# Writing and loading the third and fourth pair of heads first, and 13 filler matmuls for 16, in an attention and feed-forward kernel

## The chip, the cores and the metric

The kernel runs on the 8 cores of one Trainium2 chip, and no core talks to another. Each takes one sequence of 512 tokens by 128 channels. The metric is the device time of the slowest core in microseconds.

## The reference, cut to what matters

```
x = x + attention(layernorm(x))      # 16 heads of 8 channels, softmax(q k^T / sqrt(8) + bias(distance)) v, then Wo
x = x + ffn(layernorm(x))            # r * (relu(k)^2 Wv), r = sigmoid(xr Wr), k = xk Wk
xr = mu_r * x + (1 - mu_r) * x_prev  # x_prev: the token before
xk = mu_k * x + (1 - mu_k) * x_prev
```

The bias depends on the distance of two tokens alone: 32 buckets by 16 heads.

## The kernel before, in words

**Precision.** q and k are split into three bf16 parts each (`parts`: high, mid, low). Six products of parts, the slots, give the score. So a head's 8 channels become 48 rows (`QK_ROWS`) of `q_stack` and `k_stack`, and a pair of heads 96. A head's bias is a row of `bias_line`; one load with overlapping rows spreads it over 128 partitions as `bias_tab` (for the maxima), and another spreads three parts of a short band of it as `band_tab` (for the exponentials).

**Two passes over the scores.** The 16 heads are 8 pairs. For each pair there are 8 tiles of 128 queries by 512 keys. TensorE scores a tile (`max_scores`, L554), and VectorE adds the bias and takes the row maxima (`maximum`, L1020). GpSimd splits the 8 maxima of a pair (`split_shift`, L1221 and L1222), TensorE transposes them, and they become two more rows of `q_stack`. For the first two pairs and the last, ScalarE or VectorE places them directly. For the pairs between, ScalarE copies them (L809), and SyncE issues a small transfer that places them (`load_shift`, L460). Then TensorE scores the other way round with the shift and the bias inside (`exp_scores`, L607 and L614), ScalarE exponentiates (L826), and TensorE multiplies by v (`p_v`, L642). Four heads are a group.

**The order** is written out by hand in ticks. A tick is one tile of maxima; tick 16 is the first of the third pair, tick 24 that of the fourth, tick 32 that of the fifth. Exponentials of pair 2 (the third) begin at tick 30. TensorE holds two score tiles, so it runs at most two ticks ahead of VectorE. Each engine takes its instructions in order, and so does SyncE, which issues nearly all transfers (L447 to L480 and so on).

**Where the stacks come from.** The first two pairs are built on the core itself: selection matmuls copy rows into the stacks. For the other six, the parts of channels 32 to 127 are written to DRAM, each channel once per slot (`write_image`, L447: three writes for k, three for q), and read back pair by pair as stacks (`load_stacks`, L452 and L455), with the pair's bias table (`load_tab`, L431). In the kernel before, no stack is read before all six writes have landed. `load_band` (L437) reads the band of the first 4 heads, and later that of the other 12.

**Weights.** wq and wk come early. The other five matrices are one transfer (L472), followed by `bo` and a padded copy of wo (L479, L480); v's projection, GpSimd's preparation of the feed-forward weights (L1229 to L1232) and others wait for all three.

**The end.** The last group is normalised and projected (L652), the residual is added, and a second layer norm runs on VectorE and ScalarE. Its last step writes `zn` (L991), which TensorE transposes (L780). Between the projection and these transposes TensorE runs `WARM_FFN` matmuls that nobody reads (the fillers, L515).

Of the kernel before, what the change touches and what calls it, by code (L numbers as in the profile page):

```python
# [12 lines left out]
ALU = mybir.AluOpType  # L13
# [34 lines left out]
FIRST_CHANNELS = FIRST_HEADS * HD  # L48

# [54 lines left out]
WARM_START, WARM_NORM, WARM_STACKS, WARM_FIRST_TILE, WARM_FFN = 8, 6, 2, 2, 16  # L104
# [101 lines left out]
def attention_ffn_program(nc, x, weights, wo_padded, columns, bo_row, rel_bias, onehot, fconst, bconst, qconst,  # L206
                          select_bits, y):
    ctx = ExitStack()
    with ctx:
# [100 lines left out]
        wqk_loaded, col_loaded, rest_loaded = sem("wqk_loaded"), sem("col_loaded"), sem("rest_loaded")  # L310
# [22 lines left out]
        qk_mid, qk_low = sem("qk_mid"), sem("qk_low")  # L333
        image_written = [sem("q_image_written"), sem("k_image_written")]
# [94 lines left out]
        def _(sp):  # L429
# [11 lines left out]
            def write_image(part, t):  # L441
# [4 lines left out]
                rows = image[t][FIRST_HEADS:].rearrange("h (d s) t -> (h d) s t", s=SLOTS)  # L446
                sp.dma_start(rows[:, slots[0]:slots[-1] + 1:apart, :],  # L447
                             parts[FIRST_CHANNELS:P, t, part, :].unsqueeze(1).broadcast_to(
                                 [P - FIRST_CHANNELS, len(slots), LEN])).then_inc(image_written[t], 16)

            def load_stacks(p):
                sp.dma_start(k_stack[0:MAX_ROWS, p, :], image[1][2 * p:2 * p + 2].rearrange("a r t -> (a r) t")  # L452
                             ).then_inc(stacks_loaded[p], 16)
                for a in range(2):
                    sp.dma_start(q_stack[QK_ROWS * a:QK_ROWS * (a + 1), 2 * p + a, :], image[0][2 * p + a]  # L455
                                 ).then_inc(stacks_loaded[p], 16)
# [826 lines left out]
```

## Time and profile before

| | |
|---|---|
| time, median of 3 runs | 97.32 us (97.04 to 98.28) |
| the profiled execution's own time | 97.78 us |
| its span, slowest core (core 4) | 96.0 us |
| spans of cores 0 to 7 | 92.0, 93.7, 93.8, 95.4, 96.0, 94.2, 93.7, 91.9 us |
| busy share on core 4 | TensorE 90%, VectorE 73%, ScalarE 62%, GpSimd 29% |
| moved by DMA on core 4 | 6.36 MB |

The time is that of the slowest core. The profiled execution's time is its longest span and 1.78 us around it. The spans of the cores, which run the same program, differ by 4.1 us.

### The profile page before, as it was taken

How to read it: one execution, taken by the hardware profiler on the slowest of the kernel's cores; microseconds unless marked ns; L12 is line 12 of the kernel's file. 1: busy time of each engine (PE TensorE's matmuls, PEld its weight loads, DVE VectorE, ACT ScalarE, POOL GpSimd, SP SyncE). 2: the span in 40 equal slices, each digit the busy share in tenths (PEclk: the TensorE clock that was granted, in tenths of full speed). 3: DMA queues.
4: the chain of work that ended last, by engine and by line, in shares of the span. 5: the costliest groups of instructions: out<-in, count | busy, mean ns of one | idle time of the engine just before them, and what ended most of it. 6: DMA issues, size and time to landing. Idle time of an engine off the chain costs nothing.

```text
span 96.0 us, 3018 instructions; the slowest of 8 cores (91.9 to 96.0 us)
## 1 busy us (share of the span) xinstructions
PE 86.0 (90%) x1235; PEld 50.4 (53%) x1235; DVE 70.2 (73%) x212; ACT 59.1 (62%) x92; POOL 28.1 (29%) x59
## 2 busy tenths in 40 slices
PE   6999899999992399999999899998999999998940
PEld 2244743355431146548744477544676697954930
DVE  4686289988770688898999989999953603885670
ACT  1484764575688047947899479896578771057720
POOL 7998779948610000101001510012210130000000
PEclk9999999999999958999999999999999999999997
DMA  1845788783365991006052050000000000000003
GB/s 23 190 125 143 73 177 281 83 235 81 81 47 113 218 176 16 7 15 124 6 100 48 27 111 7 2 7 5 0 7 0 0 7 0 0 0 0 7 0 109
DMA packets 8588, 6.36 MB, mean 66 GB/s; under 512 B 2653, under 2 KB 8286, under 8 KB 8574
## 3 DMA queue, kind: packets, MB, share of 16 engines
q1 hardware_dynamic: 8238, 5.97, 30.7%
q8 instruction: 10, 0.16, 0.7%
q10 hardware_dynamic: 336, 0.20, 0.7%
q14 instruction: 4, 0.03, 0.1%
HBM read 4.66 MB, written 1.48 MB: 64 GB/s over the span
## 4 chain that ended last, share of the span: by engine, by line
PE 54%; DVE 19%; DMA 15%; SPq 4%; issue 2%; ACT 1%; POOL 0%; DVEq 0%; ACTq 0%
DVE ps_max L1020 12%; PE ps_out L642 9%; PE ps_max L554 9%; PE ps_exp L607 9%; DMA q_image<-parts 8%; DMA bias_tab<-bias_line_dram 7%; PE ps_max L515 7%; PE ps_out L515 4%; PE ps_exp L614 4%; PE ps_max L652 2%; PE ps_max L786 2%; PE ps_exp L652 2%; SPq L447 2%; PE ps_misc L642 2%; DVE maxes L1020 1%
## 5 line engine op out<-in xcount | busy, mean ns | idle before, releaser
L1020 DVE CUSTOM_DVE_ANT_0 ps_max<-ps_max,bias_tab 128x512 f32<-128x512 f32 x64 | 42.8, 710 | 7.7 <-DMA bias_tab<-bias_line_dram 3.9
L826 ACT ACTIVATE probs<-ps_exp 128x1024 f32<-128x1024 f32 x32 | 32.6, 1023 | 14.8 <-PE ps_exp L614 14.5
L554 PE MATMUL ps_max<-k_stack,q_stack 96*32 96x512 bf16 x256 | 28.5, 398 | 4.6 <-DVE maxes L1020 4.1
L607 PE MATMUL ps_exp<-q_stack,k_stack 116*32 116x512 bf16 x256 | 27.6, 391 | 0.0
L614 PE MATMUL ps_exp<-band_tab,bc_bits 96*32 96x128 bf16 (+4 forms) x256 | 20.1, 245 | 0.0
L642 PE MATMUL ps_out<-probs,v_sb 128*32 128x256 f32 (+1 forms) x200 | 18.5, 405 | 0.0
L554 PEld LDWEIGHTS ps_max<-k_stack,q_stack 96*32 96x32 bf16 x256 | 8.0, 96 | 17.1 <-DVE maxes L1020 11.9
L614 PEld LDWEIGHTS ps_exp<-band_tab,bc_bits 96*32 96x32 bf16 x256 | 9.9, 100 | 3.6 <-issue 0.4
L1221 POOL CAST shift_parts<-maxes 128x8 bf16<-128x8 f32 x8 | 1.5, 189 | 33.9 <-issue 26.3
L607 PEld LDWEIGHTS ps_exp<-q_stack,k_stack 116*32 116x32 bf16 x256 | 9.8, 98 | 2.9 <-DMA q_stack<-shift_rows 0.8
L1020 DVE DVE_READ_ACCUMULATOR2_ANT maxes<- 128x1 f32 x64 | 9.0, 141 | 0.0
L642 PEld LDWEIGHTS ps_out<-probs,v_sb 128*32 128x32 f32 x200 | 7.1, 110 | 1.7
L1242 POOL TENSOR_TENSOR o_t<-o_t,inverse_wide 128x512 f32<-128x512 f32 x3 | 3.8, 1278 | 11.7 <-DVE inverse_wide L1041 11.7
L515 PE MATMUL ps_max<-warm 128*64 128x512 bf16 x14 | 6.4, 634 | 1.0 <-DVE warm L1046 1.0
L905 ACT ACTIVATE k_stack<-bc_bits,k_scale 20x512 bf16<-20x512 bf16 x8 | 5.6, 713 | 0.2
L833 ACT ACTIVATE log_variance<-moments,eps_col 128x2 f32<-128x2 f32 x4 | 1.2, 296 | 7.3 <-DVE moments L971 7.2
L1208 POOL COPY bias_tab<-near_bias 128x768 bf16<-128x768 bf16 x6 | 5.0, 874 | 0.0
L531 PE MATMUL ps_exp<-parts,sel_bits 128*32 128x128 bf16 (+2 forms) x54 | 4.2, 308 | 0.0
L515 PEld LDWEIGHTS ps_max<-warm 128*64 128x64 bf16 x14 | 2.1, 166 | 3.5 <-issue 2.5
L1029 DVE STREAM_TRANSPOSE sums_t<-ps_misc 128x256 f32<-128x256 f32 x1 | 0.5, 450 | 4.5 <-PE ps_misc L642 4.5
L515 PE MATMUL ps_out<-warm 128*64 128x512 bf16 x16 | 3.6, 381 | 0.0
L882 ACT ACTIVATE q_stack<-ps_exp 96x384 bf16<-96x384 f32 (+1 forms) x4 | 2.2, 539 | 2.1 <-PE ps_exp L531 2.1
(138 smaller groups left out, 115.9 us busy)
## 6 DMA issues: line engine op xcount, KB each, us to landing
bias_tab<-bias_line_dram SPq DMA_DIRECT2D x8, 128.0 KB, 5.1
k_stack<-k_image SPq DMA_DIRECT2D x6, 96.0 KB, 2.5
q_stack<-q_image SPq DMA_DIRECT2D x12, 48.0 KB, 2.4
band_tab<-band_line_dram SPq DMA_DIRECT2D x3, 180.0 KB, 6.9
w_sb<-weights SPq DMA_DIRECT2D x1, 320.0 KB
q_stack<-qconst SPq DMA_DIRECT2D x2, 144.0 KB
k_image<-parts SPq DMA_DIRECT2D x1, 288.0 KB, 4.6
q_image<-parts SPq DMA_DIRECT2D x1, 288.0 KB, 5.7
```

The source lines that it names most:

```text
L515: pe.matmul(bank[0:P // 2, :], warm[:, :], warm[:, :].unsqueeze(1).broadcast_to([P, 2 * LEN // P, P // 2]), start=True, stop=True)
L531: mm = pe.matmul(bank[c * CHUNK:(c + 1) * CHUNK, cols], selection(SEL_Q + ((part * FIRST_PAIRS + p) * 2 + a) * MAX_ROWS, c), parts[:, 0, p ...
L554: mm = pe.matmul(ps_max[n % 2][c * CHUNK:(c + 1) * CHUNK, :], q_stack[0:MAX_ROWS, 2 * p + a, first:first + CHUNK], k_stack[0:MAX_ROWS, p, ...
L607: pe.matmul(ps_exp[e % 2][c * CHUNK:(c + 1) * CHUNK, a, :], k_stack[0:EXP_ROWS, p, first:first + CHUNK], q_stack[0:EXP_ROWS, 2 * p + a, :] ...
L614: mm = pe.matmul(ps_exp[e % 2][c * CHUNK:(c + 1) * CHUNK, a, kb * P:kb * P + width], bits(slice(0, PARTS * CHUNK), BC_CHUNK, CHUNK), band, ...
L642: mm = pe.matmul(bank[32 * j:32 * j + 32, first:end], v_sb[:, kb, GH * g + j, :], probs[g % 2][:, j // 2, j % 2, kb, first:end], start=kb ...
L652: mm = pe.matmul(proj_banks(half)[:, n, 0:DIM], o_t[g][:, blk * P:(blk + 1) * P], wo_pad[:, g, :], start=g == 0, stop=g == LAST)
L826: nc.scalar.activation(probs[g % 2][:, p % 2, :, kb, :], ps_exp[e % 2][:, :, :], ACT.Exp).then_inc(exped, 1)
L905: nc.scalar.activation(k_stack[MAX_ROWS:EXP_ROWS, p, :], bits(slice(MAX_ROWS, EXP_ROWS), BC_KEYS, LEN), ACT.Copy, scale=k_scale[MAX_ROWS:E ...
L1020: nc.vector.tensor_tensor_reduce(ps_max[n % 2][:, :], ps_max[n % 2][:, :], window, 1.0, -3.0e38, ALU.add, ALU.max, maxes[p % 2][:, a, qb:q ...
L1208: nc.gpsimd.tensor_copy(tab, near).then_inc(late_tab_filled, 1)
L1242: nc.gpsimd.tensor_tensor(o_t[g][:, :], o_t[g][:, :], inverse_wide[:, :], ALU.mult).then_inc(o_normed, 1)
```

## The change

The six writes of channels 32 to 127 become twelve: channels 32 to 63 (pairs 2 and 3) first, with semaphores of their own, then channels 64 to 127. The band's parts are stored in DRAM ahead of the first image write instead of behind three of them. The k stack of pair 2 is loaded as soon as its part of the k image has landed, then its q stacks and table, then all of pair 3. The remaining writes, the band of the other 12 heads, wo padded and the three feed-forward matrices follow. wv and wo are still loaded early, with `bo`. GpSimd prepares the feed-forward weights after the fourth pair's split, and no longer after the first. `WARM_FFN` is 13 for 16.

```diff
-WARM_START, WARM_NORM, WARM_STACKS, WARM_FIRST_TILE, WARM_FFN = 8, 6, 2, 2, 16
+WARM_START, WARM_NORM, WARM_STACKS, WARM_FIRST_TILE, WARM_FFN = 8, 6, 2, 2, 13
...
-            sp.dma_start(w_sb[:, 2:7, :], weights[:, 2:7, :]).then_inc(rest_loaded, 16)
             sp.wait_ge(line_stored, 16)
             load_tab(0)
+            sp.dma_start(w_sb[:, WV:WO + 1, :], weights[:, WV:WO + 1, :]).then_inc(wv_loaded, 16)
+            sp.dma_start(bo_sb[:, :], bo_row).then_inc(wv_loaded, 16)
...
-            sp.dma_start(bo_sb[:, :], bo_row).then_inc(rest_loaded, 16)
-            sp.dma_start(wo_pad[:, :, :], wo_padded).then_inc(rest_loaded, 16)
-            for part in range(PARTS):
-                write_image(part, 1)
             sp.wait_ge(band_split, PARTS)
             sp.dma_start(band_line_dram.rearrange("c h m -> h c m"), band_parts[:, :, :]).then_inc(band_stored, 16)
+            for part in range(PARTS):
+                write_image(part, 1, FIRST_CHANNELS, NEXT_CHANNELS, next_image_written)
             load_tab(1)
             for part in range(PARTS):
-                write_image(part, 0)
+                write_image(part, 0, FIRST_CHANNELS, NEXT_CHANNELS, next_image_written)
             sp.wait_ge(band_stored, 16)
             load_band(0, GH)
+            sp.wait_ge(next_image_written[1], 16 * PARTS)
+            load_k_stack(FIRST_PAIRS)
+            sp.wait_ge(next_image_written[0], 16 * PARTS)
+            load_q_stacks(FIRST_PAIRS)
+            load_tab(FIRST_PAIRS)
+            load_k_stack(FIRST_PAIRS + 1)
+            load_q_stacks(FIRST_PAIRS + 1)
+            load_tab(FIRST_PAIRS + 1)
+            for t in (1, 0):
+                for part in range(PARTS):
+                    write_image(part, t, NEXT_CHANNELS, P, image_written)
+            load_band(GH, HEADS)
+            sp.dma_start(wo_pad[:, :, :], wo_padded).then_inc(wo_loaded, 16)
+            sp.dma_start(w_sb[:, FR:FV + 1, :], weights[:, FR:FV + 1, :]).then_inc(ffn_loaded, 16)
             for t in range(2):
                 sp.wait_ge(image_written[t], 16 * PARTS)
-            for p in range(FIRST_PAIRS, FIRST_PAIRS + 2):
-                load_stacks(p)
-                load_tab(p)
-                if p == FIRST_PAIRS:
-                    load_band(GH, HEADS)
...
             for p in range(1, PAIRS):
                 split_shift(p)
+                if p == 3:
+                    prepare_ffn_weights()
```

## Rows read from the trace of the kernel before

**Rows 1.** Spans of the cores and TensorE's mean granted clock.
```profile
core 3: 95.4 us, clock 0.976
core 4: 96.0 us, clock 0.975
core 5: 94.2 us, clock 1.000
...
core 7: 91.9 us, clock 1.000
```

**Rows 2.** VectorE at tick 16, cores 7, 5, 3, 4: start, us, instruction, [idle before].
```profile
28.84 0.70 DVE L1020 CUSTOM_DVE_ANT_0 ps_max<-ps_max,bias_tab 128x512 f32<-128x512 f32 x1
...
31.18 0.70 DVE L1020 CUSTOM_DVE_ANT_0 ps_max<-ps_max,bias_tab 128x512 f32<-128x512 f32 x1 [2.45 <-DMA bias_tab<-bias_line_dram]
...
31.40 0.70 DVE L1020 CUSTOM_DVE_ANT_0 ps_max<-ps_max,bias_tab 128x512 f32<-128x512 f32 x1 [3.13 <-DMA bias_tab<-bias_line_dram]
...
32.00 0.70 DVE L1020 CUSTOM_DVE_ANT_0 ps_max<-ps_max,bias_tab 128x512 f32<-128x512 f32 x1 [3.88 <-DMA bias_tab<-bias_line_dram]
```

**Rows 3.** The chain that ended last, core 4: start, us, what.
```profile
16.26 7.60 DMA q_image<-parts
...
25.17 6.80 DMA bias_tab<-bias_line_dram
```

**Rows 4.** Windows of core 4, then core 5: busy us by engine, granted clock, DMA.
```profile
32.00:36.00 4.00, 3.16 (x40) 1.43 (x43) 3.64 (x11) 1.02 (x1) 0.00 (x0) 0.65 0.96 185
...
32.00:36.00 4.00, 3.73 (x68) 1.48 (x70) 4.00 (x13) 2.05 (x3) 0.00 (x0) 1.00 0.96 211
```

**Rows 5.** SyncE's queue on core 4 in order of time: its DMA issues.
```profile
15.24 1.61 SPq L447 DMA_DIRECT2D q_image<-parts  x3
18.57 1.33 SPq L437 DMA_DIRECT2D band_tab<-band_line_dram  x3
...
24.24 0.89 SPq L455 DMA_DIRECT2D q_stack<-q_image  x2
...
25.64 1.49 SPq L437 DMA_DIRECT2D band_tab<-band_line_dram  x3
```

**Rows 6.** Time from issue to landing, core 4: tiles q_image, then bias_tab.
```profile
DMA to landing us min/median/max: 1.9/2.5/7.6
...
DMA to landing us min/median/max: 3.2/5.1/6.8
```

**Rows 7.** TensorE on core 7 at the first exponential's scores.
```profile
25.30 0.40 PE L607 MATMUL ps_exp<-q_stack,k_stack 116*32 116x512 bf16 x4 [0.32 <-DMA band_tab<-band_line_dram]
```

**Rows 8.** Windows: core 4 twice, core 7; last columns DMA share and GB/s.
```profile
11.00:37.00 26.00, 22.32 (x305) 11.07 (x307) 19.29 (x56) 15.29 (x28) 12.06 (x24) 0.93 0.72 143
...
28.00:31.00 3.00, 1.31 (x31) 0.66 (x20) 0.11 (x2) 2.81 (x5) 0.39 (x2) 1.00 0.69 95
...
24.00:31.00 7.00, 6.36 (x112) 3.22 (x111) 6.01 (x19) 5.35 (x9) 2.11 (x4) 1.00 1.05 212
```

**Rows 9.** Core 7: the first shift's issue, and who waits for shift transfers until 50 us.
```profile
36.72 0.76 SPq L460 DMA_DIRECT2D q_stack<-shift_rows  x1
...
PEld ps_exp L607 <- DMA q_stack<-shift_rows: 0.5, 2, 0.3
```

**Rows 10.** GpSimd on core 4: one step of the weights' preparation, and the splits' waits.
```profile
22.45 0.62 POOL L1230 TENSOR_SCALAR mixed_w<-w_sb,col_sb 128x128 f32<-128x128 f32 x1
...
POOL shift_parts L1221 <- issue: 26.3, 4, 9.7
```

**Rows 11.** The timeline of core 4 around the second norm's transposes.
```profile
83.93 3.64 PE L515 MATMUL ps_out<-warm 128*64 128x512 bf16 x16
...
86.15 1.28 ACT L930 ACT_TABLE_LOAD   x1
...
86.51 0.60 DVE L991 TENSOR_SCALAR zn<-x,moments,rstd 128x128 f32<-128x128 f32 x2
...
87.50 0.70 PE L780 MATMUL ps_exp<-fc_sb,zn 128*128 128x128 f32 x4
88.04 0.66 ACT L934 ACTIVATE z_t<-ps_exp 128x256 f32<-128x256 f32 x2 [0.60 <-PE ps_exp L780]
```

More of the change, by code:

```diff
@@ L48 @@
 FIRST_CHANNELS = FIRST_HEADS * HD
+NEXT_CHANNELS = 2 * FIRST_CHANNELS
 def bucket_first(k):
@@ L309, in attention_ffn_program @@
         rb_loaded, fc_loaded, bc_loaded = sem("rb_loaded"), sem("fc_loaded"), sem("bc_loaded")
-        wqk_loaded, col_loaded, rest_loaded = sem("wqk_loaded"), sem("col_loaded"), sem("rest_loaded")
+        wqk_loaded, col_loaded, wv_loaded = sem("wqk_loaded"), sem("col_loaded"), sem("wv_loaded")
+        ffn_loaded, wo_loaded = sem("ffn_loaded"), sem("wo_loaded")
         line_projected, const_projected = sem("line_projected"), sem("const_projected")
@@ L333, in attention_ffn_program @@
         qk_mid, qk_low = sem("qk_mid"), sem("qk_low")
+        next_image_written = [sem("next_q_image_written"), sem("next_k_image_written")]
         image_written = [sem("q_image_written"), sem("k_image_written")]
@@ L439, in load_band, with write_image @@
                         [[1, CHUNK], [BAND_LINE, end - first], [1, BAND]])).then_inc(band_loaded[int(first > 0)], 16)
-            def write_image(part, t):
+            def write_image(part, t, first, end, written):
                 sp.wait_ge((qk_high, qk_mid, qk_low)[part], K_PIECES if t else len(PIECES))
@@ L445, in write_image, with load_k_stack, load_q_stacks @@
                 apart = slots[1] - slots[0] if len(slots) > 1 else 1
-                rows = image[t][FIRST_HEADS:].rearrange("h (d s) t -> (h d) s t", s=SLOTS)
+                rows = image[t][first // HD:end // HD].rearrange("h (d s) t -> (h d) s t", s=SLOTS)
                 sp.dma_start(rows[:, slots[0]:slots[-1] + 1:apart, :],
-                             parts[FIRST_CHANNELS:P, t, part, :].unsqueeze(1).broadcast_to(
-                                 [P - FIRST_CHANNELS, len(slots), LEN])).then_inc(image_written[t], 16)
-            def load_stacks(p):
+                             parts[first:end, t, part, :].unsqueeze(1).broadcast_to(
+                                 [end - first, len(slots), LEN])).then_inc(written[t], 16)
+            def load_k_stack(p):
                 sp.dma_start(k_stack[0:MAX_ROWS, p, :], image[1][2 * p:2 * p + 2].rearrange("a r t -> (a r) t")
                              ).then_inc(stacks_loaded[p], 16)
+            def load_q_stacks(p):
                 for a in range(2):
@@ L752, in _ @@
                     pe.wait_ge(shift_placed, 2 * len(DIRECT_PAIRS))
+                    pe.wait_ge(wo_loaded, 16)
                     pe.wait_ge(o_normed, LAST - 1)
@@ L1226, in _ @@
             split_shift(0)
-            pool.wait_ge(rest_loaded, 16 * 3)
-            link(nc.gpsimd.tensor_scalar(mu_less[:, :], col_sb[:, 3:5], -1.0, 1.0, ALU.mult, ALU.add))
-            nc.gpsimd.tensor_scalar(mixed_w[:, 0, :], w_sb[:, FK, :], col_sb[:, 4:5], None, ALU.mult)
-            nc.gpsimd.tensor_scalar(mixed_w[:, 1, :], w_sb[:, FK, :], mu_less[:, 1:2], None, ALU.mult)
-            nc.gpsimd.tensor_scalar(w_sb[:, FV, :], w_sb[:, FV, :], 0.5, None, ALU.mult).then_inc(ffn_weights_ready, 1)
             pool.wait_ge(proj_bias_ready, 1)
@@ L1242, in multiply_inverse, with prepare_ffn_weights @@
                 nc.gpsimd.tensor_tensor(o_t[g][:, :], o_t[g][:, :], inverse_wide[:, :], ALU.mult).then_inc(o_normed, 1)
+            def prepare_ffn_weights():
+                pool.wait_ge(ffn_loaded, 16)
+                link(nc.gpsimd.tensor_scalar(mu_less[:, :], col_sb[:, 3:5], -1.0, 1.0, ALU.mult, ALU.add))
+                nc.gpsimd.tensor_scalar(mixed_w[:, 0, :], w_sb[:, FK, :], col_sb[:, 4:5], None, ALU.mult)
+                nc.gpsimd.tensor_scalar(mixed_w[:, 1, :], w_sb[:, FK, :], mu_less[:, 1:2], None, ALU.mult)
+                nc.gpsimd.tensor_scalar(w_sb[:, FV, :], w_sb[:, FV, :], 0.5, None, ALU.mult).then_inc(ffn_weights_ready, 1)
             for p in range(1, PAIRS):
                 split_shift(p)
+                if p == 3:
+                    prepare_ffn_weights()
                 if p % 2 == 0 and p >= 4:
```

5 lines of the change are left out of this document (3 added, 2 removed).

## The prediction

> **What bounds the kernel now.** I began with the spans of the cores, since the time is that of the slowest: the same program takes 91.9 us on core 7 and 96.0 on core 4 [rows 1]. A difference between cores without a difference in work has to be a wait. VectorE's timeline shows where. On core 4 it stands still for 3.88 us before tick 16, the first maximum of the third pair, and the releaser is the load of that pair's bias table; on core 3 it is 3.13, on core 5 2.45, on core 7 nothing [rows 2]. Now subtract: span minus the start of tick 16 is 91.9 - 28.84 = 63.1 on core 7, 94.2 - 31.18 = 63.0 on core 5, and 95.4 - 31.40 = 64.0 on core 3 and 96.0 - 32.00 = 64.0 on core 4 [rows 1, 2]. So from tick 16 on every core needs 63.0 us, and one more where the stall was longest. That one is TensorE's clock: after the stall it was granted 0.65 on core 4 in 32 to 36 us, the level of 1.2 GHz for most of that stretch, while core 5, after its shorter stall, kept 1.00, that is 2.4 GHz [rows 4]. The span is therefore the start of tick 16, plus 63.0, plus 1.0 if the stall is 3.1 us or more.
>
> The chain says what tick 16 waits for on core 4: the last write of the q image is issued at 16.26 and lands 7.60 later at 23.9; only then are the stacks and the table issued, the table at 25.17, and it takes another 6.80 [rows 3]. Everything behind tick 16 is bound by TensorE and VectorE in turn and isn't touched until the end.
>
> **Part 1, the images in two steps.** Six writes carried 576 KB for k and 576 KB for q (96 channels, 6 slots, 1 KB each). The first step now carries a third, 192 and 192 KB. Its issues can't come earlier, since they wait for the parts themselves: q's last would start at 16.3 and end at 16.85 as now [rows 5]. What falls is the queue ahead of it, which also loses 256 KB of padded wo and 192 KB of feed-forward weights. The next issues are the band of 4 heads (1.33 us, [rows 5]; its wait for the stored band goes, as that store is issued some 4 us earlier), so SyncE is free at 18.2. The k stack goes out by 18.7. The landing of q's small writes isn't in the trace. Transfers to and from that image took 1.9 to 7.6 us [rows 6], which bounds it from both sides; a saving beyond the short end is excluded, because it was found in a queue that was nearly empty. I take 3.5, nearer the short end, since of the bytes that stood ahead of it (1305 KB issued from 11.6 us up to it) 537 KB stay. That gives 20.4; two q stacks cost 0.89 [rows 5], so the table of pair 2 is issued at about 21.3. A table's landing took 3.2 to 6.8 us with a median of 5.1 [rows 6]; with 5.1 it is there at 26.4. VectorE could start tick 16 at 32.00 - 3.88 = 28.1 [rows 2]. There are 1.7 us to spare. With both short ends it lands at 23.4; with both long ends at 16.9 + 7.6 + 0.9 + 6.8 = 32.2, where it lands now. The stall goes in the likeliest case: **-3.9 us at tick 16 of core 4, and -1.0 for the clock.**
>
> By the Trainium skill (DMA: Bandwidth & Descriptors, section "Anatomy of one DMA — SWDGE (gpsimd) path"), a transfer costs about 2.0 us whatever its size, mostly the receipt at its target, so that small writes hardly gain; with that figure as the landing, an estimate from that page, the table would be there at about 25 us, and the sum would be the same. The rows of this case say the same in their short end, 1.9 us, and they decide.
>
> **Part 2, the early band and table.** On core 7, which has no stall at tick 16, that tick still starts 0.7 us later than core 4 could, partly because the first exponential waits for its band, 0.32 us at TensorE [rows 7]. With the band's store ahead of the k image that wait should go. All cores then reach tick 16 at about 28.1 to 28.4; I take 28.2. Below nothing there is little to find: before tick 16 the engines are busy.
>
> **Part 3, the pairs behind.** Pair 3 is issued from 21.7 to 23.5 and needed at tick 24. Ticks go by at about 0.73 us, so that is 28.2 + 5.9 = 34. Cover: 10 us. If it went, the cost would be the lateness itself. What follows in the queue is new there: 768 KB of images, 540 KB of band, 256 KB of wo, 192 KB of weights, then pair 4 (320 KB), which SyncE issues once the images have landed. The total is what is moved now by 37 us, plus the 448 KB that move from before 11 us to behind. From 21.3 on these are 2396 KB with pair 3. At the 143 GB/s that core 4 had over 11 to 37 us, waits included, they take 16.8 us, to 38.1; at the 212 of a full queue on core 7 11.3 us, to 32.6; at the 95 of core 4's slowest stretch 25.2 us, to 46.5 [rows 8]. I take 14 us, to 35.3, nearer to the full queue, since this queue will be full. The band of the other 12 heads is ahead of the weights and needed at tick 30, at about 38.1; pair 4 at tick 32, at 28.2 + 11.7 = 39.9. Both are covered, by 3 us and more.
>
> The tight one is the first shift transfer, of 4 KB. On core 7 SyncE issued it at 36.72, 7.9 us behind tick 16, and although the queue was empty TensorE waited up to 0.3 us for it [rows 9]. In the new kernel it goes out at 28.2 + 7.9 = 36.1 and has no slack: whatever is queued then is paid at once. By the 14 us above the queue is empty 0.8 us before. I cost it at nothing, with bounds of 0 and 38.1 - 36.1 = 2.0 us.
>
> **Part 4, GpSimd.** The preparation moves behind the fourth pair's split. Its four instructions are under 2.2 us (0.62 for one of the two larger, [rows 10]), and the splits that come before a wait have up to 9.7 and in the mean 26.3 / 4 = 6.6 us of idle time ahead of them [rows 10], so the next split isn't late. Nothing, and nothing if the cover shrinks to 3 us. What waits behind it on GpSimd is only that split; the weights are needed 45 us later. v's projection at tick 6 needs wv, still issued near 8.3: nothing. The waits for wo come 35 us after its landing: nothing.
>
> **Part 5, three fillers less.** A filler takes 3.64 / 16 = 0.23 us, so the 13 end 0.67 us earlier, at 86.8 instead of 87.5 [rows 11]. But the transposes need zn: VectorE writes its first two blocks from 86.51 to 87.11 [rows 11]. The second transpose can thus start at 87.1 to 87.2, and the two, which now end about 0.45 after their start, at about 87.6, instead of ScalarE's copy starting at 88.04. ScalarE's table load ends at 86.15 + 1.28 = 87.43 and doesn't hold it [rows 11]. **-0.4 us**; bounds 0 and -0.67.
>
> **The sum.** 28.2 + 63.0 - 0.4 = 90.8 us of span, and 97.78 - 96.0 = 1.8 around it: **92.6 us**. That is 5.2 below the profiled execution, which was 0.46 above the median of the three runs; against that median it is 4.7, or 4.9%.
>
> **The rivals.**
>
> A. The table of pair 2 still lands late. For it speaks that all cores now write and read DRAM in the same stretch, and the long end above. With a landing at 29 to 30.5 tick 16 slips by 0.8 to 2.3: 93.4 to 94.9 us. Against it are 1.7 us of slack on the slowest core. Chance 0.16.
>
> B. The backlog of the deferred transfers meets the first shift or pair 4. 0.5 to 2.0 us: 93.1 to 94.6. For it is the missing slack of the shift [rows 9]. The Trainium skill (same page, "Queues, rings and completion order") has each engine consume one queue's descriptors in ring order, which would make that 4 KB pay the whole backlog; that the shift is waited for even in an empty queue fits, though no row shows a loaded one. Chance 0.15.
>
> C. The gain stays within 2%: the landings aren't set by this core's own bytes but by eight cores at the same memory, so that q's small writes land near 24 as now, and only the band no longer competes with the table. Tick 16 then starts near 31, at 63.0 more 94.0 of span and 95.4 with the fillers' gain. That is also the case in which the change doesn't do what it says. Chance 0.08.
>
> D. Slower: the deferred 1756 KB hold back pair 4, since SyncE stands at the images' semaphore and issues nothing else. No row before pays that. It is slower than now from the point at which pair 4 lands later than 39.9 + 4.7 = 44.6, which asks for 2396 KB at under 103 GB/s from 21.3 on; by over 2% at 46.5, at the 95 GB/s of the slowest stretch [rows 8], where it gives 92.6 + 6.6 = 99.2. A stretch of 3 us had that rate, no longer one did. Chance 0.03.
>
> E. TensorE's clock falls in the feed-forward stage, because the fillers end before the transposes can start. The row that speaks of it is core 5's: the clock stayed at 2.4 GHz after a stall of 2.45 us at VectorE [rows 2, 4], and the new gap is 0.3 us. The Trainium skill (TensorE: Matmul & The Clock Gate, "Part 1: The HAM clock gate (the "warmup" mystery)") ties the clock to how busy the engine has been, which agrees. It would cost 1 us as on core 4, so 93.6 us: inside the range, chance 0.02.
>
> **How the numbers follow.** The forecast holds with 0.56, and its own range is 91.8 to 93.1. With A, B and E it is faster by over 2% (below 95.4; 2% is about what a measurement of this kernel can tell from no change) with 0.89. C gives 0.08 to the same, D 0.03 to slower. The range has to hold 0.8: from 91.7 to 94.9 it takes in the forecast, E, and most of A and B.
>
> **What would show each step.** VectorE's idle time before tick 16 under 0.3 us on all cores, its start at 28.1 to 28.4, and spans within 0.5 us of each other. The table of pair 2 issued near 21.3 and landed by 27. No wait of TensorE for the band at tick 11 or tick 30; waits for shifts of 0.3 us as before, where 1 us would mean B. A granted clock of 1.00 from 28 to 40 on every core. ScalarE's copy of `zn` 0.4 us nearer to the end of the projection. I am wrong if the table's issue stays near 25 us (C), or if tick 16 is on time and ticks 24 to 34 are not (B or D).

## The result

| | before | after |
|---|---|---|
| time, median | 97.69 us (97.04 to 98.28, 4 runs) | 93.27 us (93.23 to 94.35, 4 runs) |
| profiled execution | 97.78 us | 93.27 us |
| its longest span | 96.0 us (core 4) | 91.1 us (core 6) |
| around the span | 1.78 us | 2.17 us |

The ratio after to before is 0.9575, with an interval of 0.9476 to 0.9674: faster. Ratios leave disturbed executions out (four of the six of the repeat below), so here and below they need not be the quotient of two medians.

Spans of the cores, as in [rows 1]. Before, equal programs differed by 4.1 us; now all eight lie between 90.1 and 91.1.

```profile
core 1: 91.0 us, clock 1.000
...
core 3: 90.1 us, clock 1.000
...
core 6: 91.1 us, clock 1.000
```

VectorE at tick 16, as in [rows 2], on cores 6 and 1 of the changed kernel. Neither row has a bracket at its end: no idle time before it. On core 4 the same tick moved from 32.00 to 27.55; of these 4.45 us 0.64 are a tick 0 that happened to start earlier (14.98 for 15.62), and 3.8 are the stall.

```profile
28.42 0.70 DVE L1036 CUSTOM_DVE_ANT_0 ps_max<-ps_max,bias_tab 128x512 f32<-128x512 f32 x1
...
27.38 0.70 DVE L1036 CUSTOM_DVE_ANT_0 ps_max<-ps_max,bias_tab 128x512 f32<-128x512 f32 x1
```

SyncE's queue on core 6 (start, us, issues), which answers [rows 5]. SyncE is through with the q writes at 16.28 (before, 15.24 + 1.61 = 16.85); the k stack follows at 17.81 and pair 2's table at 20.61, where [rows 3] had 25.17.

```profile
14.26 2.02 SPq L450 DMA_DIRECT2D q_image<-parts  x3
16.51 1.25 SPq L440 DMA_DIRECT2D band_tab<-band_line_dram  x3
17.81 0.43 SPq L455 DMA_DIRECT2D k_stack<-k_image  x1
19.70 0.86 SPq L460 DMA_DIRECT2D q_stack<-q_image  x2
20.61 0.43 SPq L434 DMA_DIRECT2D bias_tab<-bias_line_dram  x1
```

What these transfers took from issue to landing on core 6 (KB, us), which answers [rows 3, 6]: the q writes of the first step, then the table.

```profile
q_image<-parts SPq DMA_DIRECT2D x1, 96.0 KB, 4.7
q_image<-parts SPq DMA_DIRECT2D x1, 64.0 KB, 3.8
q_image<-parts SPq DMA_DIRECT2D x1, 32.0 KB, 3.7
...
bias_tab<-bias_line_dram SPq DMA_DIRECT2D x1, 128.0 KB, 5.2
```

The table is there at 20.61 + 5.2 = 25.8, 2.6 us ahead of tick 16. The wait of [rows 7] for the band is gone.

Waits for shift transfers, as in [rows 9] (total us, times, longest): core 6, then core 1.

```profile
PEld ps_exp L622 <- DMA q_stack<-shift_rows: 0.9, 3, 0.4
...
PEld ps_exp L622 <- DMA q_stack<-shift_rows: 1.7, 3, 1.2
```

The same stretch in windows, columns as in [rows 4]: core 1, then core 6. While core 1's shift is under way the DMA engines are at 0.89 of their time and TensorE works 1.15 us of 2.00; on core 6 they are at 0.23 and TensorE is full.

```profile
36.00:38.00 2.00, 1.15 (x24) 0.37 (x16) 1.99 (x7) 1.02 (x1) 0.00 (x0) 1.00 0.89 169
...
36.00:38.00 2.00, 2.00 (x44) 0.70 (x36) 2.00 (x7) 1.04 (x3) 0.00 (x0) 1.00 0.23 29
```

The end of core 6, which answers [rows 11]. From the fillers' start to ScalarE's first `z_t` it is 83.28 - 79.61 = 3.67 us; before, 88.04 - 83.93 = 4.11.

```profile
79.61 2.99 PE L530 MATMUL ps_out<-warm 128*64 128x512 bf16 x13
...
82.19 0.60 DVE L1007 TENSOR_SCALAR zn<-x,moments,rstd 128x128 f32<-128x128 f32 x2
82.68 1.20 PE L796 MATMUL ps_exp<-fc_sb,zn 128*128 128x128 f32 x4
...
83.28 0.39 ACT L950 ACTIVATE z_t<-ps_exp 128x256 f32<-128x256 f32 x1 [0.16 <-PE ps_exp L796]
```

GpSimd on core 6, against [rows 10]: the preparation stands behind the fourth split, and the next split still waits 3.47 us for VectorE. The cover held.

```profile
39.92 0.19 POOL L1237 CAST shift_parts<-maxes 128x8 bf16<-128x8 f32 x1 [5.54 <-issue]
...
40.77 0.62 POOL L1258 TENSOR_SCALAR mixed_w<-w_sb,col_sb 128x128 f32<-128x128 f32 x1
...
45.95 0.19 POOL L1237 CAST shift_parts<-maxes 128x8 bf16<-128x8 f32 x1 [3.47 <-DVE maxes L1036]
```

### The profile page after: what moved, and what is told of

The parts are those of the page before. It is cut to its first block, busy times and chain, and to the rows that moved or that the text cites. A ratio compares the mean times of both kernels' runs of the same rounds, so it can differ in the third digit from the quotient of the medians.

```text
span 91.0 us, 3020 instructions; the slowest of 8 cores (90.1 to 91.1 us)
## 1 busy us (share of the span) xinstructions
PE 82.4 (91%) x1232; PEld 48.3 (53%) x1232; DVE 70.8 (78%) x212; ACT 59.0 (65%) x92; POOL 28.0 (31%) x59
## 3 DMA queue, kind: packets, MB, share of 16 engines
HBM read 4.66 MB, written 1.48 MB: 68 GB/s over the span
## 4 chain that ended last, share of the span: by engine, by line
PE 51%; DVE 32%; DMA 6%; ACT 4%; issue 3%; DVEq 0%; POOL 0%
DVE ps_max L1036 16%; PE ps_max L569 9%; PE ps_out L657 8%; PE ps_exp L622 8%; DMA q_stack<-shift_rows 3%; PE ps_exp L629 3%; PE ps_exp L546 3%; DMA x_in<-x 3%; PE ps_max L667 2%; ACT probs L842 2%; PE ps_max L802 2%; DVE xn L1007 2%; DVE maxes L1036 2%; PE ps_misc L657 2%; PE ps_out L750 2%
## 5 line engine op out<-in xcount | busy, mean ns | idle before, releaser
L569 PE MATMUL ps_max<-k_stack,q_stack 96*32 96x512 bf16 x256 | 27.4, 384 | 1.3 <-DVE maxes L1036 1.0
L622 PE MATMUL ps_exp<-q_stack,k_stack 116*32 116x512 bf16 x256 | 26.8, 381 | 1.0 <-DMA q_stack<-shift_rows 0.9
L629 PE MATMUL ps_exp<-band_tab,bc_bits 96*32 96x128 bf16 (+4 forms) x256 | 19.6, 240 | 0.0
L530 PE MATMUL ps_max<-warm 128*64 128x512 bf16 x14 | 4.8, 503 | 1.0 <-DVE warm L1062 1.0
L1057 DVE STREAM_TRANSPOSE inverse_wide<-inverse_t 128x512 f32<-128x512 f32 (+1 forms) x5 | 3.0, 592 | 0.1
```

Of the source, the lines that this page charges most:

```text
L530: pe.matmul(bank[0:P // 2, :], warm[:, :], warm[:, :].unsqueeze(1).broadcast_to([P, 2 * LEN // P, P // 2]), start=True, stop=True)
L569: mm = pe.matmul(ps_max[n % 2][c * CHUNK:(c + 1) * CHUNK, :], q_stack[0:MAX_ROWS, 2 * p + a, first:first + CHUNK], k_stack[0:MAX_ROWS, p, ...
L622: pe.matmul(ps_exp[e % 2][c * CHUNK:(c + 1) * CHUNK, a, :], k_stack[0:EXP_ROWS, p, first:first + CHUNK], q_stack[0:EXP_ROWS, 2 * p + a, :] ...
L629: mm = pe.matmul(ps_exp[e % 2][c * CHUNK:(c + 1) * CHUNK, a, kb * P:kb * P + width], bits(slice(0, PARTS * CHUNK), BC_CHUNK, CHUNK), band, ...
L1057: nc.vector.transpose(inverse_wide[:, b.start * QUAD:b.stop * QUAD], inverse_t[:, b].unsqueeze(2).broadcast_to([P, b.stop - b.start, QUAD] ...
```

## The experiments

Two questions were open. Which of the parts of the change took the stall away: the split of the image writes, the late weights, or the early band? And what does the first shift transfer pay for the transfers deferred to it? Edits are against the kernel before or the changed one, as named.

### The split and the weights apart

**Late weights without the split.** Against the kernel before: weights and padded wo go behind pair 3, the six image writes stay whole.

```diff
-            sp.dma_start(w_sb[:, 2:7, :], weights[:, 2:7, :]).then_inc(rest_loaded, 16)
+            sp.dma_start(w_sb[:, WV:WO + 1, :], weights[:, WV:WO + 1, :]).then_inc(wv_loaded, 16)
...
-            sp.dma_start(wo_pad[:, :, :], wo_padded).then_inc(rest_loaded, 16)
...
+            sp.dma_start(wo_pad[:, :, :], wo_padded).then_inc(wo_loaded, 16)
+            sp.dma_start(w_sb[:, FR:FV + 1, :], weights[:, FR:FV + 1, :]).then_inc(ffn_loaded, 16)
```

> The kernel before with the late weights of the change alone (wo padded and the feed-forward matrices behind the band of 12 heads, GpSimd's preparation after the fourth pair's split); the six image writes are whole and the fillers are 16. My theory: the images are bound by their own bytes; their landing comes at most 1 us earlier, the stall before tick 16 stays at 2.5 us or more on the slowest core, and the time is 96 to 97. Rival: 448 KB at some 200 GB/s are 2.2 us, and the landing comes earlier by that much: stall under 1.7 us, no fall of the clock, 94.5.

Measured: 96.99 us (96.18 to 97.75, 10 runs), ratio 0.9935 (0.989 to 0.9981). Six of eight cores stall at tick 16, by 0.69 to 2.96 us (its profiled execution took 97.75 us, above the median). VectorE on core 4:

```profile
31.71 0.70 DVE L1023 CUSTOM_DVE_ANT_0 ps_max<-ps_max,bias_tab 128x512 f32<-128x512 f32 x1 [2.96 <-DMA bias_tab<-bias_line_dram]
```

Core 4 issues the q stacks, which wait for the image's landing, at 24.73, against 24.24 in [rows 5]. But its tick 0 is 0.6 us later too (16.25 for 15.62). By the median of the eight cores the q stacks go out at 23.3 and not at 24.3: taking 448 KB out of the queue brought the landing forward by 1.0 us, and the stall stayed on six cores. The time fell by some 0.6%. On no core does TensorE wait for the band, although its store still stands behind the three whole k writes.

**The split without the late weights.** Against the changed kernel: both transfers go back to where they were.

```diff
+            sp.dma_start(w_sb[:, FR:FV + 1, :], weights[:, FR:FV + 1, :]).then_inc(ffn_loaded, 16)
             sp.wait_ge(line_stored, 16)
             load_tab(0)
...
+            sp.dma_start(wo_pad[:, :, :], wo_padded).then_inc(wo_loaded, 16)
             sp.wait_ge(band_split, PARTS)
...
-            sp.dma_start(wo_pad[:, :, :], wo_padded).then_inc(wo_loaded, 16)
-            sp.dma_start(w_sb[:, FR:FV + 1, :], weights[:, FR:FV + 1, :]).then_inc(ffn_loaded, 16)
```

> The changed kernel with the late weights back where they were: the three feed-forward matrices ahead of the first table, wo padded ahead of the band's store. My theory: the split of the writes did it; 448 KB in the queue from 7 to 11 us are gone before q's small writes are issued, the table of pair 2 is issued at most 1 us later, tick 16 isn't late, and the time stays at 93.3 within 0.3. Rival: the weights' leaving is what made room; with them back the table lands 2 us later, tick 16 is late by up to 1.5 us on the slowest core, and the time is 94.8.

Measured: 93.75 us (93.17 to 94.25, 4 runs), ratio 0.9605 (0.9542 to 0.9667). The interval overlaps that of the whole change. One core of eight, core 0, has a rest of the stall:

```profile
27.85 0.70 DVE L1036 CUSTOM_DVE_ANT_0 ps_max<-ps_max,bias_tab 128x512 f32<-128x512 f32 x1 [0.55 <-DMA bias_tab<-bias_line_dram]
```

The q stacks go out at 20.8 by the median of the cores, where the changed kernel has 19.6, which is 1.2 us later and a little more than the 1 us expected; the slack before tick 16 covers that on seven cores. Together the two runs show it: the split of the writes, with the read-back that waits for the first step alone, took the stall away. The late weights bring the landing forward by about 1 us, of which tick 16 needed that 0.55 us on one core.

**The tables first.** Against the kernel before: the tables of pairs 2 and 3 need no image, so SyncE can issue them ahead of its wait.

```diff
             load_band(0, GH)
+            load_tab(FIRST_PAIRS)
+            load_tab(FIRST_PAIRS + 1)
             for t in range(2):
                 sp.wait_ge(image_written[t], 16 * PARTS)
             for p in range(FIRST_PAIRS, FIRST_PAIRS + 2):
                 load_stacks(p)
-                load_tab(p)
```

> The kernel before with one thing moved: the bias tables of pairs 2 and 3 are issued ahead of the wait for the images, not behind it. My theory is that the table, with a landing of 5 us and more, was the last of three transfers, and that the stacks, which then go out at 23.9 and take 2 to 3 us, are there by 27.5: the stall before tick 16 falls from 3.9 to under 0.5 us on every core, spans are near 91.5 and the time near 93.8, without splitting any write. Rival 1: the images themselves were late, so the stacks are too: the wait moves to TensorE's stacks at tick 16 and the time is 96 or more. Rival 2: the 256 KB of tables ahead push the images' landing back by about 1.2 us: 95.

Measured: 97.23 us (96.51 to 98.12, 10 runs), ratio 0.9968 (0.9922 to 1.0013): no gain. The table is on time, and tick 16 of core 4 is late nonetheless, for another transfer: 30.16, with VectorE waiting for TensorE and TensorE for its q stack. The queue, the wait and the tick on core 4:

```profile
19.31 2.38 SPq L431 DMA_DIRECT2D bias_tab<-bias_line_dram  x2
...
22.56 0.89 SPq L455 DMA_DIRECT2D q_stack<-q_image  x2
...
PEld ps_max L555 <- DMA q_stack<-q_image: 3.2, 1, 3.2
...
30.16 0.70 DVE L1021 CUSTOM_DVE_ANT_0 ps_max<-ps_max,bias_tab 128x512 f32<-128x512 f32 x1 [2.86 <-PE ps_max L555]
```

The trace of before named the table because it was issued last. Issued first, it handed its place to the stacks, and on core 3 to the band (1.8 us). What is late at tick 16 is the pair as a whole; a reordering inside it moves the name of the wait and little of the time (from tick 0 to tick 16 core 4 takes 15.35 us, before 16.38).

**The band's store late.** Against the changed kernel: it goes back behind the three k writes.

```diff
-            sp.wait_ge(band_split, PARTS)
-            sp.dma_start(band_line_dram.rearrange("c h m -> h c m"), band_parts[:, :, :]).then_inc(band_stored, 16)
             for part in range(PARTS):
                 write_image(part, 1, FIRST_CHANNELS, NEXT_CHANNELS, next_image_written)
+            sp.wait_ge(band_split, PARTS)
+            sp.dma_start(band_line_dram.rearrange("c h m -> h c m"), band_parts[:, :, :]).then_inc(band_stored, 16)
             load_tab(1)
```

> The changed kernel, but the band's parts are stored behind the three small k writes, as in the kernel before, and not ahead of them. My theory: ahead of it are now 192 KB and not 576, so the band of 4 heads comes at most 1 us later; the first exponential at tick 11 waits for it on few cores, by 0.5 us at most, and the time is within 0.5 us of the changed kernel's. Rival: the early store is what brought tick 16 to the same time on all cores; with it late, tick 16 slips by 0.7 us or more behind tick 0 on several cores.

Measured: 95.09 us (94.21 to 98.26, 4 runs), ratio 0.978 (0.9698 to 0.9863). The part it was made for shows nothing: from tick 0 to tick 16 every core takes 12.57 us, as in the changed kernel, and none waits for the band. With the writes split and the weights late, the store's place is worth nothing up to tick 16. The time is more than the expected 0.5 us from the changed kernel's, and it was lost elsewhere: first-shift waits of 0.8, 1.8, 2.2, 0.4, 1.7, 1.2, 0.3 and 0.3 us on cores 0 to 7. Core 2 shows the whole price: the wait, the DMA share meanwhile, and the clock behind it.

```profile
36.00:38.00 2.00, 1.15 (x24) 0.37 (x16) 1.99 (x7) 1.02 (x1) 0.00 (x0) 1.00 1.09 252
...
39.01 0.40 PE L622 MATMUL ps_exp<-q_stack,k_stack 116*32 116x512 bf16 x4 [1.87 <-DMA q_stack<-shift_rows]
...
40.00:42.00 2.00, 2.00 (x30) 1.62 (x26) 0.71 (x3) 1.49 (x2) 0.99 (x4) 0.50 0.22 46
```

From tick 16 (27.37) to tick 32 (41.91) it needs 14.5 us, where a core without such a wait needs 11.7. So a wait of about 2 us cost 2.8, as the granted clock fell to 0.50, the level of 1.2 GHz. Whether the store's place has a part in these waits isn't shown; the changed kernel has them too, as the repeat below shows.

### The fillers

**Sixteen, and eight.** Against the changed kernel, one number each.

```diff
-WARM_START, WARM_NORM, WARM_STACKS, WARM_FIRST_TILE, WARM_FFN = 8, 6, 2, 2, 13
+WARM_START, WARM_NORM, WARM_STACKS, WARM_FIRST_TILE, WARM_FFN = 8, 6, 2, 2, 16
```

> The changed kernel with 16 fillers again; everything else stays. My theory: the transposes then wait for the fillers once more, ScalarE's first copy of zn starts 4.1 us behind the start of the fillers and no longer 3.67, and the time is 0.4 us above that of the changed kernel (93.7 for 93.3). Rival 1: fillers cost their whole length, 0.67 us. Rival 2: they are hidden behind the norm, and the time stays at 93.3.

> The changed kernel with 8 fillers. My theory: with 13 the transposes already wait for zn and hardly for the fillers; ScalarE's table load ends 0.17 us before its first copy of zn, so at most 0.1 to 0.2 us is left to gain, and TensorE stands idle for 1.2 us, after which its clock stays at 2.4 GHz: the same time within 0.3. Rival 1: 0.25 us more gain per filler, 1.1 us in all. Rival 2: the clock falls to 1.2 GHz in the feed-forward stage, and the time is 1 us or more above.

Measured: 94.79 us (94.05 to 98.0, 6 runs), ratio 0.9694 (0.9629 to 0.9759), with 16; 94.01 us (93.68 to 99.47, 6 runs), ratio 0.9628 (0.9576 to 0.9681), with 8. The end itself is sharper than these. From the fillers' start to the first `z_t` it is 4.11 before, 4.11 with 16, 3.66 with 13 and 3.66 with 8 (medians of the cores); to the output's issue 9.23, 9.23, 8.78 and 8.78. So in these profiles three fillers less give 0.45 us, and five more taken away give nothing: from 13 on, `zn` sets the transposes. Core 0 with 8 fillers:

```profile
79.25 1.91 PE L530 MATMUL ps_out<-warm 128*64 128x512 bf16 x8
...
82.32 1.20 PE L796 MATMUL ps_exp<-fc_sb,zn 128*128 128x128 f32 x4 [1.15 <-DVE zn L1007]
82.91 0.39 ACT L950 ACTIVATE z_t<-ps_exp 128x256 f32<-128x256 f32 x1 [0.16 <-PE ps_exp L796]
...
82.00:84.00 2.00, 1.56 (x7) 1.16 (x8) 1.10 (x5) 1.58 (x4) 0.00 (x0) 1.00 0.00 0
```

In this execution the 1.15 us of idle time cost no clock: it is granted at 1.00 behind it. Of the six executions with 8 fillers two took 97.74 and 99.47 us, and in each of them two cores have a mean clock of 0.90 to 0.92, lower than any core of the other kernels here. There is no trace of these two, so that fewer fillers never cost the clock isn't shown.

### The first shift and what stands ahead of it

**The changed kernel once more**, unaltered, beside the next three.

> The changed kernel unaltered, as the measure for the three that run beside it. Both theories: 93.3 to 93.8 us; on a core whose tick 0 starts early (14.8 us for 15.6) the first shift is waited for by 1 us or more, which eats its lead.

Measured: a median of 95.6 us (93.8 to 96.0, 6 runs), ratio 0.9656 (0.9575 to 0.9737), beside a median of 97.67 of the kernel before. The changed kernel isn't steady: its first four executions lay between 93.23 and 94.35, and of these six only two are below 95.5. The profile is of one of the other four, 95.79 us. It has first-shift waits of 0.4 to 2.2 us, five of eight at 1.4 or more, and its two longest cores, 93.5 and 93.2, are the two that waited 2.2 and 2.0. Core 1 of it behind the wait, where the clock is at 1.2 GHz as on core 2 above:

```profile
40.00:42.00 2.00, 2.00 (x27) 1.48 (x23) 0.76 (x2) 0.98 (x1) 0.55 (x3) 0.50 0.43 65
```

In this one profile the extra time is the shift's wait and the clock behind it. Of the other three there is no trace.

**Weights last.** Against the changed kernel: padded wo and the feed-forward matrices go behind pair 4 and the first shift.

```diff
-            sp.dma_start(wo_pad[:, :, :], wo_padded).then_inc(wo_loaded, 16)
-            sp.dma_start(w_sb[:, FR:FV + 1, :], weights[:, FR:FV + 1, :]).then_inc(ffn_loaded, 16)
...
                 load_shift(p)
+                if p == FIRST_LOADED:
+                    sp.dma_start(wo_pad[:, :, :], wo_padded).then_inc(wo_loaded, 16)
+                    sp.dma_start(w_sb[:, FR:FV + 1, :], weights[:, FR:FV + 1, :]).then_inc(ffn_loaded, 16)
```

> The changed kernel, but wo padded and the feed-forward matrices (448 KB) are issued behind the first shift's transfer and not ahead of pair 4. My theory of the first shift: it goes into SyncE's queue behind what is still to be moved, and these 448 KB are the last of it; without them the queue is empty by 34 us, TensorE's wait for shifts is 0.4 us at most on every core, early cores keep their lead, and the time is 0.2 to 0.5 us under that of the changed kernel beside it. Rival: the wait comes from the transfer's own latency or from other cores at the memory; it stays where it is 1 us or more, and the time doesn't move.

> The kernel with the 448 KB behind the first shift once more, beside the next one. Waits for shifts of 0.5 us at most on every core, ticks 16 to 32 in 11.7 us, and 93.1 to 93.7 us. Its slowest core is the one whose tick 0 is latest.

Measured: 93.63 us (93.12 to 94.49, 6 runs), ratio 0.9595 (0.9542 to 0.9648); the second time 93.39 us (93.2 to 93.75, 6 runs), ratio 0.9638 (0.961 to 0.9665). In the first profile no core waits over 0.4 us for its first shift, and ticks 16 to 32 take 11.7 us on all eight. In the second, six cores wait 0.3 and two 1.2 and 1.3. Both of these started early (tick 0 at 14.90 and 15.01), so they had that time to give. Core 7 of the second:

```profile
PEld ps_exp L623 <- DMA q_stack<-shift_rows: 1.5, 2, 1.3
...
36.00:38.00 2.00, 1.25 (x24) 0.37 (x16) 2.00 (x8) 1.02 (x1) 0.00 (x0) 1.00 0.82 97
```

Against core 1 of the first, which waits 0.4 us at most:

```profile
36.00:38.00 2.00, 1.96 (x45) 0.92 (x41) 2.00 (x8) 1.02 (x1) 0.00 (x0) 1.00 0.38 91
```

I counted cores whose first shift was waited for by 0.8 us or more. Where the weights are issued ahead of pair 4 (the changed kernel twice, 16 fillers, 8 fillers, band's store late) it is 18 of 40, or 12 of 32 without the repeat; with them early 1 of 8; with them last 2 of 16 (and none of 8 in the last run of this part, which has them last too).

The same 40 cores show when it happens. The first shift is issued about 7.9 us behind tick 16, so its time follows the core's tick 0, while the loads ahead of it land when the queue has got to them. On 20 of the 40 the first q stack of pair 4, which stands ahead of the shift in the queue, lands some 1.5 us or more behind the shift's issue; all 18 waits of 0.8 us or more are among these. On the other 20 the wait is 0.7 us at most. In the changed kernel core 1 issues that q stack at 31.54 and core 6 at 31.51. Below is each core's time to landing and then the issue of the shift, core 1 first:

```profile
DMA to landing us min/median/max: 5.6/5.6/5.6
35.25 0.77 SPq L465 DMA_DIRECT2D q_stack<-shift_rows  x1
...
DMA to landing us min/median/max: 4.3/4.3/4.3
36.29 0.77 SPq L465 DMA_DIRECT2D q_stack<-shift_rows  x1
```

So on core 1 the stack lands at 37.1, 1.9 us behind the shift's issue, and on core 6 at 35.8, 0.5 us ahead of it. With the weights last it lands at most 0.4 us behind the issue on all 16 cores. The two that wait 1.2 and 1.3 us there (0.2 and 0.4 us behind) don't fit, and what held their shift isn't shown. The counts are small, but they point one way: the wait goes with what is still under way when the shift is issued, and long waits are rarer with the 448 KB out of its way.

**The shift in another queue.** Against the changed kernel: ScalarE, which makes the copy, issues the transfer too. SyncE's wait for the copy goes with it, so SyncE no longer holds the loads of pairs 5 to 7 back.

```diff
-                load_shift(p)
...
+                act.wait_ge(shift_copied, p - FIRST_LOADED + 1)
+                act.dma_start(q_stack[SHIFT_ROW:SHIFT_ROW + SHIFTS, 2 * p:2 * p + 2, :],
+                              shift_rows[p % 2][:, :]).then_inc(shift_loaded[p % 2], 16)
```

> The changed kernel, but ScalarE issues the five shift transfers from its own queue, right behind its copy. If it is the order within SyncE's queue that delays the first shift, the wait falls under 0.4 us on every core, though the DMA engines are as busy; if it is the busy engines, it stays. ScalarE pays some 0.1 to 0.6 us of issue each time, with 65% of it busy; I expect the time within 0.5 us of the changed kernel's, more likely below.

Measured: 98.89 us (98.49 to 99.27, 6 runs), ratio 1.0146 (1.0099 to 1.0194): the gain is gone, and the time is 1.5% above that of the kernel before, less than the 2% that would be called slower. First-shift waits are 2.3 to 4.7 us, although nothing stands ahead of these 4 KB in their queue. The loads of pairs 5 to 7, no longer held back, are under way beside them. Core 3: the issue, the wait, and the window with the engines at 1.03.

```profile
36.07 1.09 ACTq L822 DMA_DIRECT2D q_stack<-shift_rows  x1
...
PEld ps_exp L616 <- DMA q_stack<-shift_rows: 4.4, 1, 4.4
...
35.00:40.00 5.00, 2.96 (x57) 1.29 (x49) 3.40 (x11) 2.06 (x3) 0.00 (x0) 1.00 1.03 249
```

**The same, with SyncE held back.** SyncE keeps its wait, so the loads behind start as in the changed kernel.

```diff
                     load_tab(p + FIRST_PAIRS)
-                load_shift(p)
+                sp.wait_ge(shift_copied, p - FIRST_LOADED + 1)
```

> The changed kernel with the shift transfers issued by ScalarE, as in the run before that came out slower, but SyncE still stands at the copied shift before it issues the next pair's loads, as it does in the changed kernel. So the queue ahead of the first shift is what it was (up to 2.2 us of waiting), and only the queue that carries the 4 KB differs. Theory of the engines: the DMA engines are shared, the first shift waits as long as from SyncE's queue, 0.3 to 2.2 us over the cores, and the time is within 1% of the changed kernel's. Theory of the order within the queue: it no longer waits behind the backlog, 0.4 us at most on every core.

Measured: 95.15 us (94.02 to 97.67, 8 runs), ratio 0.9738 (0.967 to 0.9806), no better than the changed kernel. In its profile (an execution of 97.67 us) first-shift waits are 0.4, 1.0, 0.7, 2.0, 0.7, 1.0, 3.2 and 2.9 us. Core 3:

```profile
PEld ps_exp L617 <- DMA q_stack<-shift_rows: 2.4, 2, 2.0
...
36.00:38.00 2.00, 1.97 (x36) 0.60 (x28) 2.00 (x7) 0.83 (x2) 0.00 (x0) 1.00 1.07 314
```

Neither run gained from the queue of its own, and both show the engines full while the transfer is under way. So a queue of its own doesn't shield the transfer. How busy the 16 shared engines are fits most waits, but not all: core 6 of the second profile with weights last waited 1.2 us at a share of 0.37 in 36 to 38. Whether the order within SyncE's queue has a part of its own isn't settled, because the comparison has a flaw: here pair 5's loads start together with the shift (35.94 and 35.95 on core 5) and not behind it, and an issue by ScalarE takes 1.09 to 1.23 us where SyncE takes 0.77. What share of the 2 to 3 us those make wasn't measured apart.

### Where the late cores come from

**Three fillers at the first norm.** In the kernel with weights last, the slowest core was one with a late tick 0: 17.06 in one profile, 16.29 in the other. The six fillers ahead of the first norm's transposes take 1.48 us on some cores and 2.77 on others, so three might save what six cost.

```diff
-WARM_START, WARM_NORM, WARM_STACKS, WARM_FIRST_TILE, WARM_FFN = 8, 6, 2, 2, 13
+WARM_START, WARM_NORM, WARM_STACKS, WARM_FIRST_TILE, WARM_FFN = 8, 3, 2, 2, 13
```

> The same kernel with 3 filler matmuls for 6 ahead of the first norm's transposes. On cores whose tick 0 is late (15.6 for 14.8 us) these six ran at 0.46 us each, at 1.2 GHz, and ended at 8.75, when xn had been ready since 8.0; on the others at 0.22 us they ended before it. My theory: with three they end by 7.5 everywhere, tick 0 of the late cores comes 0.5 to 0.8 us earlier, the early cores don't move, and the time falls by 0.5 us to 92.9 against its neighbour. Rival: the clock rises later because less ran before, the transposes and projections take what the fillers gave, and tick 0 stays or is later by up to 1 us.

Measured: 96.73 us (95.94 to 97.05, 12 runs), ratio 0.9937 (0.9901 to 0.9972), some 3.3 us above the kernel with six. Five cores reach tick 0 at 18.51 to 19.51, three at 15.74 to 16.09. Core 7:

```profile
7.00:9.00 2.00, 1.20 (x4) 0.53 (x5) 1.84 (x6) 1.81 (x4) 1.64 (x5) 0.70 0.03 6
9.00:17.00 8.00, 8.00 (x43) 4.34 (x44) 2.80 (x7) 3.37 (x10) 6.23 (x14) 0.50 0.57 101
```

In 7 to 9, with 0.80 us idle, the granted clock falls, and TensorE runs the next 8 us at 1.2 GHz, all of it busy. The idle time in that window isn't the whole cause: with six fillers core 7 of the second profile stood idle for 0.99 us in 7 to 9 and kept 1.00. Cores 0 and 1 of this run are late too (18.51 and 18.83), with a recorded clock of 1.00 throughout. Against the expectation, taking three fillers away cost 3.3 us instead of giving 0.5. At the second norm five of 13 were not missed in the execution profiled.

## Why the prediction was right, and where it missed

**The forecast.** 90.8 of span and 1.8 around it, 92.6; measured 91.1 and 2.17, 93.27. The 0.67 between them: tick 16 at 28.42 for 28.2 (+0.2), from there to the end 62.7 for 62.6 (+0.1), and around the span 2.17 for 1.78 (+0.4), a term I had carried over and not forecast. That the first four executions all lie inside the range owes something to luck: in the repeat four of six are above its 94.9.

**Span = tick 16 + 63.0.** Held: span less tick 16 is 62.65 to 62.85 on seven cores, which is 63.0 with the fillers' 0.4 taken off. Core 1 has 63.6, for its shift.

**The split moves the table's issue to 21.3, its landing to 26.4.** Measured 20.61 and 25.8. The small q writes landed in 3.7 to 4.7 us on core 6 where I took 3.5 between bounds of 1.9 and 7.6; the k stack went out earlier than the 18.7 I gave it. By the Trainium skill (DMA: Bandwidth & Descriptors, "Anatomy of one DMA — SWDGE (gpsimd) path") the fixed cost of a transfer is about 2.0 us. The 32 KB write took 3.7 here, with eight cores at work, and the measurement decides. The sum doesn't hang on this, as 2.6 us of slack were left. That the split did it, and neither the bytes of the weights nor the order of table and stacks, is shown by three runs (0.9935, 0.9605, 0.9968) and by the band's store late: tick 16 is free of the stall wherever the writes are split, whichever one of the other two parts is missing, but for 0.55 us on one core. The split with neither of them, and whole writes with the early band, weren't run.

**The early band takes the wait at tick 11 away.** The wait went, and with it some 0.4 us: ticks 0 to 16 take 12.57 us now and took 28.84 - 15.88 = 12.96 on core 7. But with the store late again they still take 12.57. And with the weights late and the writes whole, no core waits for the band, and the two cores without a stall take 12.57 and 12.58 us. The step gave the right size, but the early store isn't needed for it: late weights alone take the wait away, and with the weights early and the other parts in place it is gone too.

**The clock stays at 1.00.** Held on every core from 28 to 40 us in this profile. In the windows of other runs with split writes that are shown above it fell behind the shift, and once at the first norm, and not at tick 16. The condition itself, that the clock costs 1.0 us if the stall is 3.1 us or more, was drawn from too few cores. With the weights late and the writes whole, core 3 stalled for 2.11 us at tick 16 and took 64.3 us from there to the end, where 63.0 was the rule, with this clock behind the stall:

```profile
32.00:34.00 2.00, 2.00 (x30) 1.03 (x26) 1.65 (x7) 0.58 (x1) 0.00 (x0) 0.54 1.08 260
```

The forecast didn't feel this, as the stall went as a whole.

**GpSimd and v's projection at nothing, fillers at -0.4.** Held: 3.47 us of cover, and 0.45.

**The step that failed: "I cost it at nothing", the first shift.** It rested on "by the 14 us above the queue is empty 0.8 us before", at 35.3. The last load of that queue, the table of pair 4, landed at 37.3 to 39.4 on the eight cores, so from 21.3 on the queue took 16 to 18 us and not 14. The 143 GB/s of [rows 8], waits included, had given 38.1; going nearer to the 212 was the mistake. On core 1 the DMA engines were at 0.89 of their time in 36 to 38, and the shift cost it 0.9 to 1.2 us. This core is ahead by 1.0 us at tick 16 (27.38 for 28.42), which is why the slowest core, and so the time, doesn't show it. The lead has a part in the wait, as core 1 issued its shift 1.0 us before core 6 did; but core 3, with the same lead, waited only 0.4 us. Ticks 16 to 32 took it 12.58 us, the others 11.7 to 11.9. Rival B had this mechanism, at 0.5 to 2.0 us and a chance of 0.15. By the count above it befell 18 cores of 40 where the weights stand ahead, and on core 2 with the band's store late it cost 2.8 us, over my bound of 2.0. The chance was too small, and the price lacked the clock behind the wait. The profiled execution of the repeat, 95.79 us and outside the range, is that case.

B's reason held in part. I had leaned on a rule of the Trainium skill (DMA: Bandwidth & Descriptors, "Queues, rings and completion order") that an engine consumes one queue's descriptors in ring order. The waits in SyncE's queue agree, as they follow the landing of what stands ahead (18 of the 20 cores above). It isn't the whole price, for in a queue of their own, with more loads beside them, the 4 KB paid no less. There the section "Issuing engines are not separate DMA queues" on that page of the Trainium skill applies: transfers run on the same 16 engines whoever starts them, and a second issuer saves only its sequencer's time. By that rule the move to ScalarE gives nothing, and the trace agrees, with 2.0 us of wait at a DMA share of 1.07 on core 3.

**C, D, E.** Tick 16 did move (C). Pair 4 was never late (D). With 13 fillers no core lost its clock at the transposes, and with 8 the gap of 1.15 us cost none in the execution profiled (E); the two long executions with 8 leave a doubt.

**Still open.** Why the same queue is through with pair 4's loads later on some cores than on others, with equal programs (their table landed between 37.3 and 39.4), and why six cores waited 0.8 us or more in the repeat and one in the first profile. What makes six equal fillers take 1.48 or 2.77 us, which decides which core is last.

**A better version?** With the weights last the medians are 93.63 and 93.39, and the spread of the six runs is 1.4 us the first time and 0.6 us the second; beside the first the changed kernel gave 93.8 to 96.0. By ratio (0.9595 and 0.9638 against 0.9656 and 0.9575) the intervals overlap. It is at least as fast and looks steadier; faster isn't shown.

## What to carry to other kernels

When a read-back through DRAM is late, cut the writes to what the first reader needs before touching the order of the reads: the transfer that the trace names may be merely the one issued last, and here moving it ahead changed little but the name. Put deferred bytes behind the last small transfer that nothing covers, not merely behind the large ones, for here a small transfer paid for what was still under way on the shared DMA engines, and a queue of its own didn't shield it. When several cores run one program, subtract the time of a common tick from each core's span: it tells what a stall costs, and which core hides one behind an early start.

## What the hardware showed that I had not expected

- 4 KB alone in ScalarE's queue were waited for by 2.3 to 4.7 us; on core 3, with 4.4 us, the DMA engines were at 1.03 and 249 GB/s.
- 32 KB written to DRAM took 3.7 us to land on core 6, 96 KB 4.7; over the eight cores it was 2.8 to 4.4 and 2.8 to 5.0.
- TensorE's granted clock fell to 0.50 behind a wait of 1.87 us (core 2, band's store late) and stayed at 1.00 behind one with 0.01 us of work in 2.00 us, on core 5 of the kernel before:

```profile
30.00:32.00 2.00, 0.01 (x2) 0.01 (x2) 0.82 (x3) 1.50 (x3) 0.00 (x0) 1.00 0.68 154
```

- The same six matmuls at the start take nearly twice as long on one core as on another, with a recorded clock of 1.00 on both. With the weights last, core 0 of the second profile, then core 1 of the first:

```profile
6.05 2.77 PE L531 MATMUL ps_max<-warm 128*64 128x512 bf16 x6
```

```profile
5.78 1.48 PE L531 MATMUL ps_max<-warm 128*64 128x512 bf16 x6
```
